# The quantising multiply of the hidden activations: from VectorE into int8 to GpSimd into f32, with two ScalarE passes to round

### What is the reference?

```python
def act_quant(x):
    scale = 127.0 / jnp.clip(jnp.max(jnp.abs(x), axis=-1, keepdims=True), 1e-05)
    return jnp.clip(jnp.round(x * scale), -128, 127) / scale
...
def _L0_ffn_ref(x, w1, conv_w, conv_b, w2):      # d_model 1024, d_hidden 4096
    h = bit_linear(x, w1)                        # act_quant(x), ternary w1
    h = depthwise_conv1d(h.transpose(0, 2, 1), conv_w, conv_b)   # 3 taps over tokens
    h = jax.nn.silu(h.transpose(0, 2, 1))
    return bit_linear(h, w2)                     # act_quant(h), ternary w2
...
x = layernorm(x + attention(x))                  # softmax over the query axis
x = layernorm(x + _L0_ffn_ref(x, ...))
```

### What does the change do?

VectorE's multiply goes to GpSimd, which writes f32 into one of two buffers (there were three of int8). ScalarE then adds a large constant in place, which rounds, waits for that, and subtracts the constant while writing bf16. GpSimd multiplies three slots ahead of the step on TensorE (VectorE did two ahead), and the second product trails the first by one slot more.

```diff
-    F_u8 = [ar.put(f"F_u8_{i}", [128, 2, 256], I8) for i in range(3)]
+    F_q = [ar.put(f"F_q{i}", [128, 2, 256], F32) for i in range(2)]
...
-    LAG = 6
+    LAG = 7
...
     # VectorE's program
-        def quantise(c, k): ...
-            dve.tensor_tensor(
-                out=F_u8[q % 3][:],
-                in0=F_g[c % 2][:, 2 * kk:2 * kk + 2, t0:t0 + 256],
-                in1=F_sbc[c % 2][:, t0:t0 + 256].unsqueeze(1)
-                .to_broadcast([128, 2, 256]),
-                op=ALU.mult).then_inc(u8_done, 1)
...
-            step = w2_step_of(n + 2)
-            if step:
-                quantise(*step)
...
     # ScalarE's program
-            act.wait_ge(u8_done, q + 1)
-            act.copy(out=F_g[c % 2][:, 2 * kk:2 * kk + 2,
-                                    half * 256:(half + 1) * 256],
-                     in_=F_u8[q % 3][:]).then_inc(gq_done, 1)
+            act.wait_ge(scaled_done, q + 1)
+            act.activation(out=F_q[q % 2][:], in_=F_q[q % 2][:], func=AF.Identity,
+                           bias=magicc[:, 0:1], scale=1.0).then_inc(rounded_done, 1)
+            act.wait_ge(rounded_done, q + 1)
+            act.activation(out=F_g[c % 2][:, 2 * kk:2 * kk + 2,
+                                          half * 256:(half + 1) * 256],
+                           in_=F_q[q % 2][:], func=AF.Identity, bias=nmagicc[:, 0:1],
+                           scale=1.0).then_inc(gq_done, 1)
...
     # GpSimd's program
+        def quantise(c, k):
+            half, kk = divmod(k, 16)
+            q = HCH * c + k
+            if kk == 0:
+                pool.wait_ge(sbc_done, c + 1)
+                pool.wait_ge(g_done, HCH * (c + 1))
+            if q >= 2:
+                pool.wait_ge(gq_done, q - 1)
+            t0 = half * 256
+            pool.tensor_tensor(
+                out=F_q[q % 2][:],
+                in0=F_g[c % 2][:, 2 * kk:2 * kk + 2, t0:t0 + 256],
+                in1=F_sbc[c % 2][:, t0:t0 + 256].unsqueeze(1)
+                .to_broadcast([128, 2, 256]),
+                op=ALU.mult).then_inc(scaled_done, 1)
...
                 edge(n)
             if 1 <= n <= NS - HCH:
                 carry(n - 1)
+            step = w2_step_of(n + 3)
+            if step:
+                quantise(*step)
```

More of the change, by code:

```diff
@@ L10 @@
 FP8 = mybir.dt.float8e4
-I8 = mybir.dt.int8
 AF = mybir.ActivationFunctionType
@@ L181, in build_program @@
     F_diag = ar.put("F_diag", [128, 4, 128], F32)
-    F_u8 = [ar.put(f"F_u8_{i}", [128, 2, 256], I8) for i in range(3)]
+    F_q = [ar.put(f"F_q{i}", [128, 2, 256], F32) for i in range(2)]
+    ar = area(200, 201)
     F_carry = ar.put("F_carry", [128, HCH, 2], F32)
@@ L271, in build_program @@
     sbc_done = signal("sbc_done")
-    u8_done = signal("u8_done"); gq_done = signal("gq_done")
+    scaled_done = signal("scaled_done"); rounded_done = signal("rounded_done")
+    gq_done = signal("gq_done")
     w2_mm = signal("w2_mm"); acc_mm = signal("acc_mm")
@@ L1452, in silu, with round_rows @@
                            ).then_inc(g_done, 1)
-        def to_bf16(c, k):
+        def round_rows(c, k):
             half, kk = divmod(k, 16)
             q = HCH * c + k
-            act.wait_ge(u8_done, q + 1)
-            act.copy(out=F_g[c % 2][:, 2 * kk:2 * kk + 2,
-                                    half * 256:(half + 1) * 256],
-                     in_=F_u8[q % 3][:]).then_inc(gq_done, 1)
+            act.wait_ge(scaled_done, q + 1)
[6 more added lines that the diff above has]
+                           scale=1.0).then_inc(gq_done, 1)
         def copy_scales(c):
@@ L1464, in copy_scales @@
             if c >= 2:
-                act.wait_ge(u8_done, HCH * (c - 1))
+                act.wait_ge(scaled_done, HCH * (c - 1))
             act.copy(out=F_sbc[c % 2][:], in_=B[7][:]).then_inc(sbc_done, 1)
@@ L1511, in scalar_program @@
             if step:
-                to_bf16(*step)
+                round_rows(*step)
             if n >= HCH and n % HCH == 3 and n // HCH <= NC:
```

### What did one profiled run look like?

How to read it: one execution, slowest core, us unless ns; L and a number is a source line. 1 busy time by engine, 2 the same in 40 slices (tenths; PEclk the granted TensorE clock), 3 DMA queues, 4 the chain that set the end, 5 groups by cost and what they waited for, 6 DMA issues and landing times.

```text
span 1712.8 us, 30242 instructions; the slowest of 8 cores (1695.7 to 1712.8 us)
## 1 busy us (share of the span) xinstructions
PE 1508.5 (88%) x7416; PEld 674.1 (39%) x7416; DVE 1330.9 (78%) x2593; ACT 921.2 (54%) x1396; POOL 423.0 (25%) x803
## 2 busy tenths in 40 slices
PE   5899989899988797669999999999999999999886
PEld 2444444344433343224434434334434334334332
DVE  1267666567766568999999999989989989989954
ACT  5255554456654339985555555545545546546533
POOL 0112221222221122332233323324314313311101
PEclk9899999999998777879999999999999999999998
DMA  9856666546655854450111101101101101101101
GB/s 293 277 182 214 217 215 197 182 162 208 206 173 177 262 183 131 159 173 1 42 34 50 50 25 50 50 26 50 50 25 50 50 26 50 51 1 50 50 25 50
DMA packets 54717, 191.30 MB, mean 112 GB/s; under 512 B 6800, under 2 KB 6800, under 8 KB 54032
## 3 DMA queue, kind: packets, MB, share of 16 engines
q1 hardware_dynamic: 45840, 160.00, 29.4%
q0 software_dynamic: 8704, 29.37, 4.9%
HBM read 143.20 MB, written 46.14 MB: 111 GB/s over the span
## 4 chain that ended last, share of the span: by engine, by line
DVE 35%; PE 28%; issue 21%; ACT 6%; DMA 5%; DVEq 3%; POOL 1%; SPq 1%; ACTq 0%; POOLq 0%
DVE F_y L1125 7%; PE bank L605 6%; PE bank L760 6%; DVE F_y L1135 6%; DVE F_u L1207 4%; PE bank L543 4%; PE bank L724 4%; PE bank L589 3%; DVE F_Mn L1156 3%; PE bank L554 3%; ACT F_g L1450 2%; DVE F_hs L1115 2%; DVE F_bst L1232 2%; ACT W2st L1422 2%; DMA xTst_s<-xt 2%
## 5 line engine op out<-in xcount | busy, mean ns | idle before, releaser
L760 PE MATMUL bank<-W2q,F_g 128*128 128x512 fp8e4 x2048 | 493.9, 383 | 50.3 <-DVE F_xt L1222 32.5
L724 PE MATMUL bank<-F_xq,W1q 128*128 128x512 bf16 x2048 | 504.9, 392 | 23.9 <-DVE F_hs L1115 23.9
L760 PEld LDWEIGHTS bank<-W2q,F_g 128*128 128x128 bf16 x2048 | 198.2, 98 | 311.5 <-issue 92.3
L724 PEld LDWEIGHTS bank<-F_xq,W1q 128*128 128x128 fp8e4 x2048 | 204.1, 101 | 289.1 <-issue 86.6
L1450 ACT ACTIVATE F_g<-F_y,cbc 128x512 bf16<-128x512 f32 x256 | 184.0, 719 | 234.6 <-DVE F_y L1135 229.5
L1438 ACT ACTIVATE F_y<-F_hs,taps 128x512 f32<-128x512 f32 x256 | 184.4, 720 | 163.3 <-DVE F_hs L1115 84.2
L1115 DVE TENSOR_TENSOR F_hs<-bank,F_m 128x512 f32<-128x512 f32 x256 | 175.4, 685 | 62.6 <-PE bank L724 51.2
L1612 POOL COPY F_carry<-F_hs 128x2 f32<-128x2 f32 x224 | 140.5, 627 | 210.1 <-DVE F_hs L1115 210.1
L1135 DVE SCALAR_TENSOR_TENSOR F_y<-F_hs,taps,F_y 128x512 f32<-128x512 f32 (+1 forms) x256 | 190.2, 743 | 0.9
L1125 DVE SCALAR_TENSOR_TENSOR F_y<-F_hs,taps,F_y 128x512 f32<-128x512 f32 (+1 forms) x256 | 189.5, 740 | 0.0
L1606 POOL COPY F_hs<-F_carry 128x2 f32<-128x2 f32 x256 | 108.2, 424 | 299.6 <-DVE F_y L1135 299.6
(11 more groups left out here) (133 smaller groups left out, 1421.3 us busy)
## 6 DMA issues: line engine op xcount, KB each, us to landing
Wst<-w1t SPq DMA_DIRECT2D x64, 512.0 KB, 7.9
xr<-x SPq DMA_DIRECT2D x32, 512.0 KB, 4.6
s_xln<-xln POOLq DMA_DIRECT2D x32, 512.0 KB, 3.7
Wst<-w2t SPq DMA_DIRECT2D x32, 512.0 KB, 7.9
W2st<-w2t SPq DMA_DIRECT2D x32, 512.0 KB, 3.3
F_xt<-s_xln SPq DMA_DIRECT2D x32, 512.0 KB, 4.7
out<-F_xt SPq DMA_DIRECT2D x32, 512.0 KB, 2.9
xTst<-xt SPq DMA_DIRECT2D x24, 512.0 KB, 6.4
```

The source lines that it names most:

```text
L724: mm = pe.matmul(out=B[4 + n % 3][:].rearrange("p (j t) -> p j t", t=128), lhsT=W1q[:, s // 8, e8, (s % 8) * 128:(s % 8 + 1) * 128], rhs=F ...
L760: return pe.matmul(out=B[i][:], lhsT=g[:, cs, t0:t0 + 128], rhs=W2q[:, cs, (i % 2) * 512:(i % 2 + 1) * 512], start=(cs == 0), stop=(cs == ...
```

### What were the times without the change?

| what | value |
|---|---|
| times of three runs | 1717.29, 1789.37, 1898.59 us |
| the profiled execution's own time, and its span | 1714.38 us, 1712.8 us |
| busy: PE, DVE, ACT, POOL | 88%, 78%, 54%, 25% of the span |
| multiply into int8, DVE (line 1207) | 256 x 681 ns |
| int8 to bf16, ACT (line 1458) | 256 x 604 ns |
| middle tap and SiLU, ACT (lines 1438, 1450) | 256 x 720 and 719 ns |
| left and right taps, DVE (lines 1125, 1135) | 256 x 740 and 743 ns |
| running maximum and minimum, DVE (lines 1154, 1156) | 240 x 416 ns each |

### Faster or slower?

The kernel now needs 0.82% more time.

The changed kernel takes 1730.8 us in the median of five runs (1729.36 to 1736.53). Five runs of the kernel before have their median at 1717.98 us, and the ratio is 1.0082, with a 95% interval of 1.0061 to 1.0102: 0.8% slower. (Some executions take longer while the cores of one or both dies show a lower granted clock, as the 1789.37 and 1898.59 us shown ahead; every ratio here leaves them out.) The profiled execution took 1736.53 us, with a span of 1735.0 us.

A forecast was written before the change was run, and what follows sets the result against it. VectorE (3.20 us a slot) and TensorE (3.46) set the feed-forward pace, with GpSimd's multiply blocking VectorE as the deciding cost. It put 44 us on top of 1717 us, yet predicted 1755 us, range 1695 to 1815.

The forecast's parts named there:

- the direction: Whole kernel: chances 0.47 for slower by over 2%, 0.35 for within 2%, 0.18 for faster by over 2%.
- VectorE's relief: Feed-forward stage: the change takes 0.61 to 0.68 us a slot off VectorE, from 3.20 down to some 2.6.
- The mechanism: Feed-forward slots: GpSimd reads and VectorE's two-input SBUF work, about 2.0 us a slot, exclude each other for whole instructions.
- The multiply's time: GpSimd's multiply of 512 elements with two inputs: estimated 1.0 to 1.3 us, from a 1024-element cast of 1.04 us.
- the price of the blocking: Feed-forward slots: VectorE goes from 2.6 to 3.4 or 3.8 us; 0.2 us lost over some 220 slots, 44 us.
- ScalarE's second pass: Feed-forward slots: two passes of about 0.72 us replace one of 0.60; ScalarE stays near 2.9 us, below TensorE.
- The sum: Whole kernel: 44 us more than the undisturbed 1717 us; prediction 1755 us.
- its own earlier step: Feed-forward stage: if nothing else happened, TensorE alone sets the slot and at most 45 us come back.
- The rival of 1695 us: Feed-forward slots: GpSimd's multiply falls into VectorE's idle time behind TensorE's 3.46 us, waits shrink; no separate chance given.

### Why was the prediction wrong?

It forecast 1755 us, 2.2% slower than 1718; the kernel takes 1730.8 us, 0.8% slower. The size was nearly three times too large, one term was missing, and the direction came out right for another reason than the one given.

- **What made the time.** The main cause is that GpSimd's multiply takes back 2.1 of the 2.5 points that VectorE's relief gains, so that the rest of the change, which costs 1.2%, isn't paid for. With the multiply put back on VectorE and the rest of the change kept (two ScalarE passes, two f32 buffers, the longer lag), the kernel takes 1.012 of the time before. With the multiply cut to two columns of 512, so that neither engine really has it, it takes 0.987. With the whole multiply on GpSimd, as changed, it takes 1.008. These three give the 1.2% (1.000 to 1.012), the 2.5 points (1.0118 to 0.9872) and the 2.1 (0.9872 to 1.0082).
- **The mechanism was named.** GpSimd's multiply shuts VectorE out. With the multiply cut to two columns VectorE is busy for 1186.8 us, and in the changed kernel for 1267.5. So, of the 144 us by which VectorE's busy time would have fallen (1330.9 to 1186.8), 81 came back as waiting inside the convolution's taps and the running maxima and minima. An unused multiply added to the kernel before costs 9% with no other change. The Trainium skill, page "SBUF — State Buffer", section "Who interferes with whom", says that a VectorE instruction with two SBUF inputs contends with a GpSimd instruction that reads SBUF, and that one with at most one SBUF input doesn't, outside the two-port modes. The trace agrees: the tap with two SBUF inputs goes from 742 ns in the median to 1658 at most, while the dequantisation, with one input from PSUM and one from SBUF, never takes over 694. How much of the 2.1 points is blocking, and how much is GpSimd's 1.2 us on the way to the rounded tile, which the cut multiply shortens too, wasn't separated.
- **The multiply's time was right.** Forecast 1.0 to 1.3 us; measured 1.16 at the shortest, 1.25 in the mean. The Trainium skill, page "GPSIMD Engine Reference", section "Elementwise — side-by-side cycle accounting", gives about 2.6 cycles an element at 1.2 GHz for two inputs, an estimate of 1.1 us for 512, just below the shortest here.
- **The step that failed was the price of the blocking.** It had a multiply of 1.2 us push VectorE's slot (one group of 128 channels) from 2.6 to 3.4 or 3.8 us, above the 3.20 of before, and a loss of 0.2 us a slot. The blocking measured 81 us over 256 multiplies, 0.32 us each, so VectorE's mean slot without residuals stays near 2.9 us (2.6 and 0.32), below TensorE's 3.46. On the slowest core more than half of the 256 multiplies stretched no VectorE instruction: no tap, maximum or minimum began well inside them, since VectorE was waiting for TensorE or at work on something that isn't blocked, such as the dequantisation. A slot with both products grew by 0.05 us (853.0 us for 218 slots, 859.5 for 217), not 0.2. Blocked taps still spoil the moments at which TensorE needs VectorE: from 800 to 1600 us its waits for the residuals stayed at 27.6 us (30.9 before), and those for the chunk's maxima rose from 9.3 to 15.7.
- **ScalarE's second pass was left out of the sum**, since ScalarE's 2.9 us a slot are below TensorE's 3.46. A second pass added to the kernel before costs 1.5% alone (0.7 to 2.4%), and TensorE's waits for rounded tiles rise from 13.7 to 22.0 us in 800. A busy time below the slot says nothing about the way to the tile.
- **The direction was luck.** The forecast had the kernel slower because the blocking would outweigh what VectorE saves. It doesn't: 2.1 points against 2.5, a gain of 0.4 from the move, within the noise. What is left on the slow side is the rest of the change, which the forecast put at nothing.
- **The sum began at the wrong place.** It added 44 us to the 1717 of before, which makes 1761 and not 1755. By its own earlier step an unblocked kernel would have been up to 45 us faster than 1717; the one with two columns is 22 us faster (0.987 x 1718 = 1696 us).
- **The rival of 1695 us**, in which the multiply falls into VectorE's idle time, didn't come about, though that time is nearly what the kernel with two columns takes. So about 1.3% was to be had from the move if the multiply had met nothing, with the passes as they are.
- **The costs don't add in every order.** With one ScalarE pass instead of two in the changed kernel, rounding left out, it took 1.026 of the time before: the multiply then met the right tap in each slot shown. In the changed kernel the second pass thus costs time on the way to the tile and also shifts the multiply to where it hurts less. The 1.2, 2.5 and 2.1 hold for the order given above.

The lag isn't behind the loss: with six slots instead of seven, the changed kernel took 1.0115 of the time before, no better than with seven. The two buffers instead of three weren't tried alone.

### What carries over to other kernels?

Before work goes from VectorE to GpSimd, count VectorE's instructions with two SBUF inputs around it: here a multiply of 1.25 us cost VectorE 0.32 us in the mean where it had waits to spare, and one of 1.45 us cost it 0.67 where it had next to none. See what starts the moved instruction, because that sets which of VectorE's instructions it meets; here a shorter ScalarE stage ahead of it made the meeting worse (1.026 instead of 1.008 of the time before). Price a longer chain of handovers by what waits at its end, not by the engine's busy time: a second ScalarE pass cost 1.5% while ScalarE had room.

### What did the runs show of the hardware?

- A blocked VectorE instruction shows no idle time ahead of it: the wait is inside its recorded length (1.65 us for a tap of 0.74). A group's longest, beside its median, gives it away; in the changed kernel the median didn't move (742 ns).
- Small instructions can be caught as well: the scalar product on 128x4 elements that prepares the output scales took 222 ns in the median and 1189 at the longest in the changed kernel; before, at most 224.
- Two programs that differ by one ScalarE pass settle into different rhythms. With two passes most meetings are spread or missed (34 of 256 right taps over 1 us, 860 ns in the mean); with one, the multiply hits it in about half of the slots, in those shown one after the other at a distance of 3.50 us (124 of 256, 1177 ns).
- TensorE's waits can cost more than their own length. With a second ScalarE pass in the kernel before, TensorE idled 8.3 us longer in the stretch with both products, and its matmuls took 8.1 us more, as the granted clock stood at the lower level for 43.5 us instead of 29.0. The total of the waits doesn't set it: the changed kernel idles 70.3 us there and has 25.1 us at the lower level (means of the cores).
